# One branch on TensorE and ScalarE for a two-layer graph network, x updated ahead of the statistics, and one record load moved up

**Trace summary.** One profiled execution on the slowest core, in us unless ns is written; L12 is line 12 of the kernel. 1 busy time (PEld: TensorE's weight loads), 2 busy tenths in 40 slices (PEclk: granted clock), 3 DMA queues, 4 the chain that ended last, 5 costly groups with the idle time before them and its releaser, 6 DMA issues.

```text
span 908.9 us, 19755 instructions
## 1 busy us (share of the span) xinstructions
PE 823.0 (91%) x5447; PEld 618.6 (68%) x5447; DVE 529.5 (58%) x2141; ACT 474.9 (52%) x1903; POOL 426.6 (47%) x431
## 2 busy tenths in 40 slices
PE   5676699999989999888898979998999999999997
PEld 3235488899878988778787868985555556555554
DVE  7988789999879978777777867855000004000002
ACT  1102799999979979777777867862010002000001
POOL 1777767777777777777777777300000000000000
PEclk9855699999989999998888988998999999999999
DMA  8699757476656676655556554465888886888872
GB/s 317 175 358 357 227 154 210 146 197 200 170 160 190 190 184 172 190 175 165 166 165 170 181 152 155 157 217 192 310 305 294 311 310 213 302 311 301 302 262 71
DMA packets 158781, 199.65 MB, mean 220 GB/s; under 512 B 118270, under 2 KB 125357, under 8 KB 152274
## 3 DMA queue, kind: packets, MB, share of 16 engines
q1 hardware_dynamic: 129032, 138.31, 48.2%
q10 hardware_dynamic: 16330, 45.80, 13.7%
q0 software_dynamic: 13312, 14.48, 5.3%
HBM read 118.83 MB, written 78.68 MB: 217 GB/s over the span
## 4 chain that ended last, share of the span: by engine, by line
PE 39%; POOL 24%; issue 15%; DMA 11%; DVE 8%; SPq 3%; POOLq 0%; ACT 0%; DVEq 0%; ACTq 0%
PE acc L986 29%; POOL records L520 24%; DMA records<-stage 6%; DMA stage<-metaX 5%; PE acc L915 1%; PE acc L876 1%; PE acc L792 1%; PE acc L858 1%; DVE arena L1124 1%; PE acc L793 1%; PE acc L920 1%; SPq L358 1%; DVE arena L1063 1%; DVE z_sb L1378 1%; DVE stats L1141 1%
## 5 line engine op out<-in xcount | busy, mean ns | idle before, releaser
L520 POOL DMA_INDIRECT records<-stage x416 | 422.3, 1015 | 149.7 <-issue 119.9
L915 PE MATMUL acc<-ohw,ohd 128*128 128x128 f32 (+1 forms) x1300 | 278.2, 297 | 0.0
L986 PE MATMUL acc<-arena,ohd 128*128 128x447 f32 (+1 forms) x700 | 265.4, 541 | 3.8 <-DVE x_sb L1357 3.8
L676 ACT ACTIVATE arena<-acc 128x256 f32<-128x256 f32 (+1 forms) x625 | 239.4, 383 | 54.2 <-PE acc L920 40.2
L1235 DVE TENSOR_SCALAR ohd<-iotaD,rec 128x128 f32<-128x128 f32 x650 | 203.0, 312 | 82.8 <-PE acc L920 45.0
L920 PE MATMUL acc<-rec,ohs 128*128 128x66 f32 x1300 | 229.6, 260 | 0.0
L986 PEld LDWEIGHTS acc<-arena,ohd 128*128 128x128 f32 x700 | 133.5, 191 | 134.6 <-issue 134.4
L915 PEld LDWEIGHTS acc<-ohw,ohd 128*128 128x128 f32 x1300 | 209.5, 201 | 0.0
L920 PEld LDWEIGHTS acc<-rec,ohs 128*128 128x128 f32 x1300 | 208.0, 202 | 0.3
L630 ACT ACTIVATE ohw<-ohs,rec 128x128 f32<-128x128 f32 x450 | 182.6, 406 | 27.3 <-DVE ohs L1236 27.1
L1236 DVE TENSOR_SCALAR ohs<-iotaF,rec 128x128 f32<-128x128 f32 x650 | 194.8, 300 | 0.3
(11 more groups left out here) (179 smaller groups left out, 448.3 us busy)
## 6 DMA issues: line engine op xcount, KB each, us to landing
arena<-wmat SPq DMA_DIRECT2D x50, 1562.5 KB, 7.1
wmat<-arena ACTq DMA_DIRECT2D x72, 390.5 KB
rec<-records SPq DMA_DIRECT2D x25, 680.0 KB, 4.8
records<-rec SPq DMA_DIRECT2D x19, 884.0 KB, 6.7
stage<-in_edge_attr_dram SPq DMA_DIRECT2D x103, 128.0 KB
wmat<-arena ACTq DMA_DIRECT2D x24, 391.0 KB
records<-stage POOLq DMA_INDIRECT x416
records<-rec ACTq DMA_DIRECT2D x6, 884.0 KB, 8.9
```

The costliest lines, as they stand in the source:

```text
L520: pool.indirect_dma_start(out=records[:, :], out_offset=bass.IndirectOffsetOnAxis(ap=stage[0:n, k, c, REC:ROW].bitcast(I32), axis=0), in_= ...
L676: act.activation(rows[:, par, :, at:at + n], work[j % 2][:, 0:2 * P].rearrange("p (m n) -> p m n", m=2)[:, :, 0:n], ACT.Copy)
L915: pe.matmul(b[:, P:P + n], ohd[:, s, :], ohw[:, s, P - n:P], start=True, stop=(j < TC - 1), skip_group_check=True)
L986: mm = pe.matmul(acc[:, to:to + n], hslot[:, k, :], wslot[:, k, at:at + n], start=first, stop=False, skip_group_check=True)
```

**Timings so far.**

| | before |
|---|---|
| median of 3 runs | 909.8 us (909.44 to 911.75) |
| the profiled execution's own time | 910.87 us |
| its span | 908.9 us |
| TensorE busy (matmul) | 823.0 us, 91% |
| VectorE, ScalarE, GpSimd busy | 529.5, 474.9, 426.6 us |
| mean granted TensorE clock | 0.926 |
| layer matmuls, L986 | 265.4 us, x700 |
| chain that ended last | PE 39%, POOL 24%, issue 15%, DMA 11%, DVE 8% |

**Reference program.**

```python
h = jnp.maximum(_layernorm(x), 0.0)
x = x + relu(segment_sum((h @ W_lin + b_lin)[dst] + edge_attr @ W_edge + b_edge, src))
h = jnp.maximum(_layernorm(x), 0.0)
# gcn_conv(h, W, b), with self loops of weight 1:
#   deg = segment_sum(w, src);  dinv = where(deg > 0, rsqrt(deg), 0)
#   segment_sum((dinv[src] * w * dinv[dst])[:, None] * (h @ W)[dst], src) + b
x = x + gcn_conv(relu(gcn_conv(h, W1, b1)), W2, b2)
```

**Modification.** On TensorE and ScalarE the fast path becomes one If body, from the tiles to the last projection, with one Else behind it. On VectorE the additions to x of banks 4 to 6 come before the statistics of these banks and before the coefficients of bank 1. On SyncE the load of tile 23's records stands before the load of the last edges where both wait for the same scatters.

```diff
                     sp.wait_ge(scattered[k], (UNITS - 1 + n // NSTG) * 16 * STG)
+                    with sp.If(end == n + 1):
+                        load_records(T - 2, (T - 2) % NREC)
                     if n < NSTG:
                         stage_load(UNITS - 1, k, last=(k == NSTG - 1))
-                    with sp.If(end == n + 1):
-                        load_records(T - 2, (T - 2) % NREC)
...
                 act.sem_inc(sum_copied, 2 * NB)
-            with act.Else():
-                copy_sums(0, edgeT, DX)
...
-            root(0)
-            with act.If(1 - fast):
-                with act.Fori(1, NB - 1) as g:
-                    root(g)
-                root(NB - 1, 1)
-            for r in range(2):
-                with act.If(fast):
+                root(0)
+                for r in range(2):
                     def scale_rows(q, c):
...
                     weight_tiles(act, scale_rows)
                     copy_shares(2 + r)
-                with act.Else():
+            with act.Else():
+                copy_sums(0, edgeT, DX)
...
                         turn_edges(1)
-            with pe.Else():
-                chunk_sums(0)
...
-            for r in range(1, 3):
-                with pe.If(fast):
+                for r in range(1, 3):
                     def weigh_tile(q, c):
...
                     weight_tiles(pe, weigh_tile)
-                with pe.Else():
+                    for g in range(NB):
+                        pe.wait_ge(sum_copied, (r + 1) * NB + min(NB, ((g + 1) * BANK - OFF - 1) // SHARE + 1))
+                        project(r, g)
+            with pe.Else():
+                chunk_sums(0)
...
-            for g in range(NB + 2):
-                if g < NB:
-                    dve.wait_ge(proj_done, g + 1)
-                    dve.scalar_tensor_tensor(out=of(x_sb, g), in0=proj(g), scalar=0.0, in1=of(x_sb, g),
-                                             op0=ALU.max, op1=ALU.add).then_inc(rows_done, 1)
-                if 1 <= g <= NB:
-                    stats_of(g - 1)
-                if 2 <= g <= NB + 1:
-                    variances_of(g - 2)
-                if 3 <= g <= 4:
-                    coefs_of(g - 3)
+            def add_rows(g):
+
+                dve.wait_ge(proj_done, g + 1)
+                dve.scalar_tensor_tensor(out=of(x_sb, g), in0=proj(g), scalar=0.0, in1=of(x_sb, g),
+                                         op0=ALU.max, op1=ALU.add).then_inc(rows_done, 1)
+
+            add_rows(0)
+            stats_of(0)
+            variances_of(0)
+            for g in range(1, 4):
+                add_rows(g)
+                stats_of(g)
+                variances_of(g)
+            for g in range(4, NB):
+                add_rows(g)
+                if g == 4:
+                    coefs_of(0)
+            for g in range(4, NB):
+                stats_of(g)
+            coefs_of(1)
+            for g in range(4, NB):
+                variances_of(g)
             for g in range(2, NB):
                 coefs_of(g)
```

More of the change, by code:

```diff
@@ L618, in copy_shares, with root @@
                     act.activation(sumT[:, OFF + at:OFF + at + n], acc[:, to:to + n], ACT.Copy).then_inc(sum_copied, 1)
+            def root(g, n=4):
+                at = bass.ds(g * 4, n)
+                act.wait_ge(ln_var, g + 2)
+                act.activation(std[:, at], std[:, at], ACT.Sqrt).then_inc(ln_std, 1)
             fast = sorted_fits(act)
@@ L759, in _ @@
                     copy_shares(2 + r)
-                with act.Else():
+            with act.Else():
+                copy_sums(0, edgeT, DX)
+                copy_sums(1, sumT, P)
+                act.wait_ge(deg_safe, 1)
+                act.activation(degpos[:, :], deg[:, :], ACT.Sqrt).then_inc(deg_sqrt, 1)
+                for g in range(NB - 1):
+                    root(g)
+                root(NB - 1, 1)
+                for r in range(2):
                     copy_sums(2 + r, sumT, P)
@@ L996, in _ @@
                     weight_tiles(pe, weigh_tile)
-                with pe.Else():
+                    for g in range(NB):
[3 more added lines that the diff above has]
+                chunk_sums(0)
+                pe.wait_ge(sum_copied, NB)
+                chunk_sums(1)
+                pe.wait_ge(sum_copied, 2 * NB)
+                for t in range(T):
+                    mm = pe.matmul(acc[:, 7 * BANK + t:7 * BANK + t + 1], edgeT[0:DX, t * P:(t + 1) * P], sel[0:DX, :],
+                                   start=True, stop=True)
+                mm.then_inc(deg_done, 1)
+                pe.wait_ge(weights_in, 16 * 8)
+                pe.wait_ge(bias_sum, 1)
+                for g in range(NB):
+                    project(0, g)
+                for r in range(1, 3):
                     pe.wait_ge(rows_done, r * NB)
@@ L1000, in _ @@
                     chunk_sums(r + 1)
-                for g in range(NB):
-                    pe.wait_ge(sum_copied, (r + 1) * NB + min(NB, ((g + 1) * BANK - OFF - 1) // SHARE + 1))
-                    project(r, g)
+                    for g in range(NB):
+                        pe.wait_ge(sum_copied, (r + 1) * NB + min(NB, ((g + 1) * BANK - OFF - 1) // SHARE + 1))
+                        project(r, g)
         @block.vector
```

**Forecast.** The prediction took TensorE, at work almost without a gap, to set the end. Its terms, -3.5 - 2.2 - 0.2 = -5.9 us, gave 904.0 us, range 901.8 to 908.3.

**After the run.** The kernel now needs 0.6% less time.

| | before | after |
|---|---|---|
| median | 911.85 us (908.28 to 916.84, 20 runs) | 905.56 us (901.64 to 910.48, 20 runs) |
| the profiled execution's own time | 910.87 us | 904.12 us |
| its span | 908.9 us | 902.0 us |
| TensorE busy (matmul) | 823.0 us | 817.7 us |
| mean granted TensorE clock | 0.926 | 0.931 |

The ratio is 0.994, 95% interval 0.9923 to 0.9957: the kernel became faster by 0.6%, about 5.5 us (0.006 x 911.85), with 3.9 to 7.0 us in the interval. The two medians of the table lie 6.3 us apart, within it. The kernel before is 2.05 us slower here, in 20 runs, than the 909.8 us of the first 3 from which the forecast started.

The account below looks back on a forecast made before the run.

Parts of the forecast that it names:

- The gap: TensorE's idle 3.79 us between last projection matmul and first layer matmul; the change was to close it, -3.5 us.
- the jump: Ahead of the first layer: jumping over the Else body and the new branch hold TensorE; one of two explanations, no separate chance.
- VectorE's late update of x: Ahead of the first layer: the last x update, over at 625.36 us, holds TensorE; the other explanation, no separate chance.
- The clock: First layer's start: without idle time the first 17 matmuls avoid the lower 1.2 GHz level; at most -2.5 us, counted -2.2.
- The records of tile 23, loaded earlier: Tile 23: records come up to 1.8 us sooner, but tile 24 waits for the last scatter; counted -0.2 us.
- a jump that stays in another form: Strongest slower case: the hold persists, tile 24 waits and loses its clock; +1.7 us, about 911.5 us; slower overall 0.05.

**Why the prediction was right, and what it missed.**

The main cause of the gain is that TensorE no longer jumps, between the first projections and the first layer, over a long piece of code that it does not run. In the kernel before that jump is one branch instruction of 5.24 us, of which 3.79 us show as a gap. With TensorE's part of the change alone the kernel took 905.81 us against 910.5 (ratio 0.9952, the whole change's 0.994 within its interval) and the gap was 0; with nothing but the skipped code deleted, and the jump with it, the gap was 0 as well (ratio 0.9924).

- **The gap, forecast at -3.5 us.** It measured -3.79. The prediction left open whether the jump or VectorE's late update of x held TensorE. It was the jump: with the update moved up and the jump left in, the gap was still 5.19 us and the time the same (ratio 1.0002); with the jump gone and the old order kept, the layer started at once although the last update ended 3.3 us later. The releaser that the profile names for the gap, "DVE x_sb L1357", was a coincidence; the prediction was right to hold the code against it, since the first matmul waits for one bank only.
- **What the jump waits for.** In the kernel before, instruction queues move data while TensorE stands idle. The DMA view of 622.5 to 624 us (packets, MB, share):

```profile
q8 instruction: 1, 0.02, 4.1%
q14 instruction: 1, 0.01, 2.1%
```

  Queue q8 goes with TensorE's long jump: one of its packets lies inside the jump in each of the six traces that have one, in three kernels ahead of the first layer and in three behind the last projection, and the traces without a jump at a place have no such packet there. That fits a fetch of the code at the jump's target. The Trainium skill (Runtime: NRT & Kernel Launch, Instruction fetch mechanics) says that a taken branch whose target is outside the part of the program held on chip has to fetch it first. The runs agree, with 5.24, 6.12 and 6.59 us for the jump ahead of the first layer and 0.29 us for the short ones behind a layer. The cost does not grow with the length skipped: the jump at the end of the kernel after passes a longer body and took 3.73 us. From what length on a jump is long was not measured, nor what makes the first one slower than the last.
- **The clock, forecast at -2.2 us.** It measured -2.59: the first layer fell from 133.95 to 131.36 us. That the idle time alone does it was shown by putting a wait of 4.00 us back without a branch: the layer took 133.81 us and the kernel 911.54 us, against 910.5 for the kernel before.
- **The records of tile 23, loaded earlier, forecast at -0.2 us.** The mechanism was right in this: the wait moved to tile 24, whose records hang on the last scatter, and the half clock moved with it. The sign was not. From the issue of tile 24's records to the end of the first projections the four traces with the new order show 43.90, 43.70, 45.05 and 43.85 us, those with the old one 43.70, 42.37, 42.34 and 42.70: on average the new order is 1.3 us longer. The 2.09 us wait at tile 23 from which the term started is no constant of the old order either: of its four traces one more has such a wait, 1.81 us, and the other two none, where tile 24 waits 0.97 and 0.95 us at the upper clock. With the new order tile 24 waits 2.24 to 2.63 us in all four. The times do not resolve it (with this part alone, ratio 0.9994, interval 0.9976 to 1.0012).
- **What the sum lacked.** The sum has no term for where the jump goes; the prediction named a jump that stays in another form only as its way to a slower kernel. The single Else stands at the end, so TensorE now jumps over the whole general path behind its last projection, for 3.73 us, and the span ends 4.69 us behind VectorE's last instruction instead of 3.00. With that body deleted from the kernel after it is 2.96, and the time 903.35 us against 912.11 (ratio 0.9895). Half of this +1.7 us is offset by another missing term, the short jumps over a layer's Else body that are gone behind each layer, -0.43 and -0.41 us.

The sum of -5.9 us stands beside a measured -5.5, and that closeness is partly luck: the two missing terms and the records' wrong sign add about 1.3 us (+1.7, -0.8 and +0.4), while the gap and the clock gave 0.7 us more than was counted. The forecast of 904.0 us lies 1.6 us below the median of 905.56; it started from a kernel before of 909.8 us, which in 20 runs took 911.85, and from there the same sum gives 905.95.

ScalarE's part of the change was not tested alone. With TensorE's part alone both layers already took 131.35 us and no gap was left ahead of the first, so no gain of it shows there.

**What to carry to other kernels.**

On an engine that sets the end, lay the path that is taken in line and look at every taken jump over a long body, the one behind the last instruction too. Work that is already queued covers only part of it: here 5.24 us of jump, begun 1.8 us before the last queued matmul ended, showed as 3.79 us of idle time. Look for the record of the branch instruction itself; its duration says it at once. Count for such a gap what it does to the clock as well; here 3.8 us of idle time cost 6.4. And do not trust a releaser in the profile against the wait that the code has: when the named cause was moved away, the gap stayed and was called "issue".

**What the hardware showed unexpectedly.**

- A jump over unused code can cost far more than a branch does. Ahead of the first layer it took 5.24, 6.12 and 6.59 us in three kernels (the kernel before, with SyncE's order alone, with VectorE's order alone) and left TensorE idle for 3.79, 4.67 and 5.19 us. Behind the last projection it took 3.73 us in the kernel after, over a longer body. The jumps over a layer's short body took 0.29 us, and a test that leads into the body behind it 0.08 or 0.09.
- Idle times of 1.81 us and more ahead of tile 23 or 24 were each followed by a stretch at the lower clock level (1.81 us with the skipped code deleted, 2.09 us in the kernel before, 2.24 us with SyncE's order alone, 2.31 us with the gap put back, 2.47 us in the kernel after, 2.63 us with the jump at the end taken away); idle times of 0.95 us (VectorE's order alone) and 0.97 us (TensorE's branch alone) were not.
